# Graph attention with residual and norm: a new order of transfers, and PSUM emptied by another engine

**Profile.** How to read it: one execution, slowest core, us unless ns; L and a number is a source line. 1 busy time by engine, 2 the same in 40 slices (tenths; PEclk the granted TensorE clock), 3 DMA queues, 4 the chain that set the end, 5 groups by cost and what they waited for, 6 DMA issues and landing times.

```text
span 1213.4 us, 17299 instructions
## 1 busy us (share of the span) xinstructions
PE 1068.9 (88%) x5824; PEld 350.7 (29%) x5824; DVE 807.4 (67%) x1876; ACT 1065.0 (88%) x914; POOL 808.9 (67%) x702
## 2 busy tenths in 40 slices
PE   3688998989989899898999899898998989999974
PEld 2222333223323233223332233222332333332211
DVE  4767687666677676775876668767667757777501
ACT  2178999989989799898998899998998989999995
POOL 4373675955867748666768667596586775776565
PEclk9989999989999899999999999999999999999998
DMA  6692641636625455436445274163653453631200
GB/s 181 180 270 56 177 109 50 161 76 181 151 46 141 91 146 155 112 89 133 121 124 158 60 198 112 47 164 74 180 152 52 139 100 121 156 58 28 41 5 13
DMA packets 216744, 139.83 MB, mean 115 GB/s; under 512 B 197360, under 2 KB 198512, under 8 KB 216656
## 3 DMA queue, kind: packets, MB, share of 16 engines
q1 hardware_dynamic: 214112, 137.44, 45.2%
q10 hardware_dynamic: 2544, 1.29, 0.5%
HBM read 78.28 MB, written 3.07 MB: 67 GB/s over the span
## 4 chain that ended last, share of the span: by engine, by line
PE 45%; DVE 18%; issue 15%; ACT 10%; POOL 10%; ACTq 2%; DMA 1%; DVEq 0%; POOLq 0%
PE turn L801 14%; PE attended L828 11%; DVE masked_out L622 11%; PE scores L903 10%; ACT exps L586 7%; PE scores L901 6%; POOL exps L410 5%; DVE masked_out L631 2%; ACT exps L534 2%; POOL mask L403 2%; POOL normed L472 1%; ACTq L249 1%; DVE masked_out L609 1%; PE turn L769 1%; PE turn L761 1%
## 5 line engine op out<-in xcount | busy, mean ns | idle before, releaser
L410 POOL TENSOR_TENSOR exps<-exps,mask_t 128x1024 f32<-128x1024 f32 (+3 forms) x216 | 451.2, 2089 | 322.1 <-ACT exps L586 316.2
L586 ACT ACTIVATE exps<-scores 128x1024 f32<-128x1024 f32 (+3 forms) x576 | 560.8, 1024 | 87.7 <-PE scores L903 85.6
L622 DVE CUSTOM_DVE_ANT_0 masked_out<-turn,mask 128x1024 bf16<-128x1024 f32 (+1 forms) x368 | 449.6, 1222 | 166.0 <-PE turn L801 154.0
L534 ACT ACTIVATE exps<-exps 128x2048 f32<-128x2048 f32 (+3 forms) x288 | 546.1, 1897 | 3.7 <-POOL exps L410 1.0
L903 PE MATMUL scores<-q_stack,k_stack 108*128 108x512 bf16 (+3 forms) x1152 | 402.3, 380 | 38.5 <-issue 23.8
L801 PE MATMUL turn<-k_stack,q_stack 96*128 96x512 bf16 (+1 forms) x1128 | 367.4, 387 | 55.4 <-DVE halves L622 29.3
L828 PE MATMUL attended<-exps,values 128*32 128x512 f32 (+3 forms) x2304 | 303.3, 599 | 2.9 <-ACT exps L534 2.9
L631 DVE CUSTOM_DVE_ANT_0 masked_out<-turn,mask 128x476 bf16<-128x476 f32 (+1 forms) x368 | 238.7, 649 | 82.7 <-PE turn L801 79.7
L901 PE MATMUL scores<-mask_t,eye_b 128*128 128x512 bf16 (+1 forms) x720 | 274.1, 381 | 6.3 <-ACT exps L586 5.5
L801 PEld LDWEIGHTS turn<-k_stack,q_stack 96*128 96x128 bf16 (+1 forms) x1128 | 92.3, 100 | 364.8 <-DVE halves L622 153.9
L903 PEld LDWEIGHTS scores<-q_stack,k_stack 108*128 108x128 bf16 (+1 forms) x1152 | 110.1, 101 | 182.3 <-issue 47.5
(11 more groups left out here) (82 smaller groups left out, 380.5 us busy)
## 6 DMA issues: line engine op xcount, KB each, us to landing
adj_in<-in_adj_dram SPq DMA_DIRECT2D x88, 750.0 KB, 5.8
q_stack<-part SPq DMA_DIRECT2D x192, 46.9 KB, 2.1
k_stack<-part SPq DMA_DIRECT2D x168, 46.9 KB, 2.1
adj_in<-in_adj_dram SPq DMA_DIRECT2D x8, 468.8 KB
x_in<-in_x_dram SPq DMA_DIRECT2D x8, 352.0 KB
residual<-in_x_dram SPq DMA_DIRECT2D x16, 128.0 KB
out_dram<-normed SPq DMA_DIRECT2D x16, 128.0 KB
mask_t<-mask SPq DMA_TRANSPOSE x96, 4.2
```

What stands on the lines that cost most here:

```text
L410: gp.tensor_tensor(exps[m, g % EXPS, :, 0:n], exps[m, g % EXPS, :, 0:n], mask_t[m, k % 2, mt, 0:n].rearrange("m (a n) -> m a n", a=1).to_b ...
L534: act.activation(both, both, ACT.Exp, scale=SCALE).then_inc(probs_ready, 1)
L586: act.activation(exps[m, g % EXPS, :, 0:width(k)], scores[m, g % 2, :, 0:width(k)], ACT.Prelu, alpha=SLOPE).then_inc(leaky_by_act, 1)
L622: ve.tensor_tensor_reduce(out=masked_out[n, 0, 0:2 * CHUNK], in0=wide[n, :, :].rearrange("n b m -> n (b m)"), in1=mask[n, k % 2, t, 0:2 * ...
```

**Timings so far.**

| | before |
|---|---|
| time, median of 3 (lowest to highest) | 1215.17 us (1214.96 to 1216.49) |
| profiled execution: time, span | 1215.1 us, 1213.4 us |
| TensorE busy | 1068.9 us (88%) |
| ScalarE busy | 1065.0 us (88%) |
| VectorE busy | 807.4 us (67%) |
| GpSimd busy | 808.9 us (67%) |
| chain that ended last, by engine | PE 45%, DVE 18%, issue 15%, ACT 10%, POOL 10% |

**Reference program.**

```python
feats = jnp.einsum('bnf,hfo->bhno', h, kernel)
f_self = jnp.einsum('bnf,hfd->hbnd', h, attention_kernel)
f_other = jnp.einsum('bnf,hfd->hbdn', h, attention_kernel_2)
scores = jnp.einsum('hbnd,hbdm->hbnm', f_self, f_other)
masked = a[None] * scores
masked = jnp.where(masked >= 0, masked, 0.2 * masked) / jnp.sqrt(jnp.float32(ATT))
masked = masked + jnp.where(a[None] == 0, -1e9, 0.0)
attn = jax.nn.softmax(masked, axis=-1) * jnp.where(a[None] == 0, 0.0, 1.0)
node = jnp.einsum('bhnm,bhmo->bhno', jnp.transpose(attn, (1, 0, 2, 3)), feats)
node = jax.nn.relu(node + bias)
out = _layernorm(x + node.transpose(0, 2, 1, 3).reshape(-1, N, H * OUT))
```

**Modification.** VectorE copies the next graph's turned x, first parts and values out of PSUM, where ScalarE did; a first part is copied and subtracted in one go, at the slot of its product. `POOL_STEPS` is now by chunk of the graph: 9, 11 and 10 steps in place of 9 in each. SyncE loads the stacks of head 0, then the shift rows, the residual and the other heads' stacks, where it loaded the residual, heads 0 and 1, the shift rows and heads 2 and 3. At the start the adjacency tile 2 is loaded ahead of the stacks and tile 3 behind them, the early maxima go by three tiles a head in place of two, the first masks wait for the first graph's third parts, and head 0's loads of `k_stack` go in the order of their parts.

```diff
@@ -29,7 +29,8 @@
     LAG = 3
     ADJS = 4
 
-    POOL_STEPS = (0, 2, 4, 6, 8, 12, 14, 20, 22)
+    POOL_STEPS = ((0, 2, 4, 6, 8, 12, 14, 20, 22), (0, 2, 4, 6, 8, 10, 12, 15, 18, 20, 22),
+                  (0, 2, 4, 6, 8, 10, 12, 15, 20, 22))
 
     VE_STEPS = ()
     SLOTS = 3 * TILES
@@ -203,9 +204,9 @@
 
 
 
-        early_tops = [t * HEADS + h for h in range(HEADS) for t in range(2)] + list(range(2 * HEADS, CT * HEADS))
-        spare_pieces = {7: ("x_t", 0), 8: ("x_t", 1), 10: ("q_k", (0, 0)), 11: ("q_k", (0, 1)), 12: ("q_k", (1, 0)),
-                        13: ("q_k", (1, 1))}
+        early_tops = [t * HEADS + h for h in range(HEADS) for t in range(3)] + list(range(3 * HEADS, CT * HEADS))
+        spare_pieces = {9: ("x_t", 0), 10: ("x_t", 1), 11: ("q_k", (0, 0)), 12: ("q_k", (0, 1)), 13: ("q_k", (1, 0)),
+                        14: ("q_k", (1, 1))}
         spare_no = {piece: n + 1 for n, piece in enumerate(spare_pieces.values())}
         X_T_PIECES = ((0, 4), (4, 6))
 
@@ -231,7 +232,8 @@
 
         def pool_adds(k, u):
 
-            return len(POOL_STEPS) * k + sum(at <= u for at in POOL_STEPS)
+            return (sum(len(POOL_STEPS[i % CPG]) for i in range(k)) + sum(at <= u for at in POOL_STEPS[k % CPG])
+                    if k >= 0 else 0)
 
         def leaky_of(g):
 
@@ -307,16 +309,16 @@
                 load_adj(0, t)
             sp.wait_ge(first_full, 1)
             load_x(1)
+            load_adj(0, 2)
             sp.wait_ge(part1_ready, 2)
             for h in range(HEADS):
-                if h >= 2:
-                    load_adj(0, h)
                 for n in range(6):
                     if h == 0 and n == 3:
                         sp.wait_ge(part2_ready, 2)
                     if h == 0 and n == 5:
                         sp.wait_ge(part3_ready, 2)
                     load_q_rows(sp, 0, h, n)
+            load_adj(0, CT - 1)
             for t in range(CT):
                 sp.wait_ge(mask_ready, t + 1)
                 load_adj(1, t)
@@ -341,15 +343,15 @@
                     if k + 3 < CHUNKS:
                         sp.wait_ge(mask_ready, CT * (k + 2) + t + 1)
                         load_adj(k + 3, t)
+                if stacks:
+
+                    sp.wait_ge(part3_ready, g + 3)
+                    load_stacks(sp, g + 1, (0,))
+                if k + 1 < CHUNKS:
+                    load_shifts(k + 1)
                 load_residual(k)
                 if stacks:
-
-                    sp.wait_ge(part3_ready, g + 3)
-                    load_stacks(sp, g + 1, (0, 1))
-                if k + 1 < CHUNKS:
-                    load_shifts(k + 1)
-                if stacks:
-                    load_stacks(sp, g + 1, (2, 3))
+                    load_stacks(sp, g + 1, (1, 2, 3))
                 if k > 0:
                     store_chunk(k - 1)
                 if c == 0 and 2 <= g + 2 < GRAPHS:
@@ -475,6 +477,8 @@
 
             copy_own_head()
             gp.wait_ge(padded, 3)
+
+            gp.wait_ge(part3_ready, 2)
             for k in range(2):
                 for t in range(CT):
                     make_mask(k, t)
@@ -484,7 +488,7 @@
             for k in range(CHUNKS):
                 gp.wait_ge(mask_turned[k % 2], 16 * CT * (k // 2 + 1))
                 for u in range(STEPS):
-                    if u in POOL_STEPS:
+                    if u in POOL_STEPS[k % CPG]:
                         add_mask(k, u)
                     if u in MASK_AT and k + 2 < CHUNKS:
                         make_mask(k + 2, MASK_AT.index(u))
@@ -510,26 +514,12 @@
             act.dma_start(bias_row[:, :], bias.rearrange("a b h d -> (a b) (h d)").to_broadcast([TILE, F])
                           ).then_inc(bias_in, 16)
 
-            def empty_wide(kind, arg):
-                act.wait_ge(wide_full, use_no[kind, arg])
-                if kind == "x_t":
-                    act.copy(x_t[:, :, :].rearrange("f (b q) n -> f b (q n)", b=2),
-                             wide[:, :, 0:PAIRS * TILE]).then_inc(wide_read, 1)
-                elif kind == "q_k":
-                    act.copy(in_pairs(part1, arg[1]), pairs_in_turn).then_inc(part1_ready, 1)
-                elif kind == "values":
-                    for odd in range(2):
-                        last = act.copy(values[:, arg % 2, odd:TILES:2, :, 0:D],
-                                        wide[:, odd, 0:TILES // 2 * F].rearrange(
-                                            "p (q h d) -> p q h d", q=TILES // 2, h=HEADS))
-                    last.then_inc(wide_read, 1)
-
             def exp_pair(k, mt):
                 at, m = (STEPS * k + 2 * mt) % EXPS, slice(0, rows_of(mt))
                 both = exps[m, at:at + 2, :, 0:width(k)].rearrange("m g h n -> m (g h) n")
                 for u in (2 * mt, 2 * mt + 1):
                     act.wait_ge(*leaky_of(STEPS * k + u))
-                if 2 * mt in POOL_STEPS or 2 * mt + 1 in POOL_STEPS:
+                if 2 * mt in POOL_STEPS[k % CPG] or 2 * mt + 1 in POOL_STEPS[k % CPG]:
                     act.wait_ge(mask_added, pool_adds(k, 2 * mt + 1))
                 act.activation(both, both, ACT.Exp, scale=SCALE).then_inc(probs_ready, 1)
 
@@ -544,8 +534,9 @@
                 act.copy(part2[:, a * PADDED // 2:(a + 1) * PADDED // 2],
                          rest[:, a * PADDED // 2:(a + 1) * PADDED // 2]).then_inc(part2_ready, 1)
             act.wait_ge(part2_ready, 2)
-            act.wait_ge(part3_ready, 2)
-            for n in range(6):
+            for n in sorted(range(6), key=lambda n: parts_of_k[n]):
+                if parts_of_k[n] == 2:
+                    act.wait_ge(part3_ready, 2)
                 load_k_rows(act, 0, 0, n)
             act.wait_ge(first_full, 4)
             act.wait_ge(consts_gp, 7)
@@ -586,9 +577,6 @@
                         act.activation(exps[m, g % EXPS, :, 0:width(k)], scores[m, g % 2, :, 0:width(k)],
                                        ACT.Prelu, alpha=SLOPE).then_inc(leaky_by_act, 1)
                     if u % 2 == 1:
-                        for slot, kind, arg in uses[k]:
-                            if slot // 3 == u // 2 and kind in ("x_t", "q_k", "values"):
-                                empty_wide(kind, arg)
                         if g > 1:
                             exp_pair(k, u // 2 - 1) if u > 1 else exp_pair(k - 1, TILES - 1)
             exp_pair(CHUNKS - 1, TILES - 1)
@@ -652,7 +640,21 @@
                 ve.wait_ge(attended_done, TILES * (k + 1))
                 ve.tensor_copy(sums[:, 0:width(k)], attended[:, 0:width(k)]).then_inc(attended_free, 1)
 
-            def rest_of(g, a):
+            def empty_wide(kind, arg):
+                ve.wait_ge(wide_full, use_no[kind, arg])
+                if kind == "x_t":
+                    ve.tensor_copy(x_t[:, :, :].rearrange("f (b q) n -> f b (q n)", b=2),
+                                   wide[:, :, 0:PAIRS * TILE]).then_inc(wide_read, 1)
+                elif kind == "values":
+                    for odd in range(2):
+                        last = ve.tensor_copy(values[:, arg % 2, odd:TILES:2, :, 0:D],
+                                              wide[:, odd, 0:TILES // 2 * F].rearrange(
+                                                  "p (q h d) -> p q h d", q=TILES // 2, h=HEADS))
+                    last.then_inc(wide_read, 1)
+
+            def split_off(g, a):
+                ve.wait_ge(wide_full, use_no["q_k", (g, a)])
+                ve.tensor_copy(in_pairs(part1, a), pairs_in_turn).then_inc(part1_ready, 1)
                 ve.wait_ge(part1_ready, 2 * g + a + 1)
                 for odd in range(2):
                     last = ve.tensor_tensor(in_pairs(rest, a)[:, odd], pairs_in_turn[:, odd],
@@ -715,7 +717,7 @@
             ve.tensor_copy(halves[:, 0, 0], top[:, 0]).then_inc(top_ready, 1)
             shift_to_rows(0)
 
-            REST_AFTER, STATISTICS_AT = 2, 29
+            STATISTICS_AT = 29
             for k in range(CHUNKS):
                 for slot in range(SLOTS):
                     if slot % 3 < 2 and slot // 3 * 2 + slot % 3 in VE_STEPS:
@@ -733,8 +735,10 @@
                             finish(arg)
                         elif s == slot and kind == "shifts":
                             shift_to_rows(arg)
-                        elif s == slot - REST_AFTER and kind == "q_k":
-                            rest_of(*arg)
+                        elif s == slot and kind == "q_k":
+                            split_off(*arg)
+                        elif s == slot and kind in ("x_t", "values"):
+                            empty_wide(kind, arg)
                     if slot == STATISTICS_AT and k > 0:
                         statistics(k - 1)
             empty_attended(CHUNKS - 1)
@@ -897,11 +901,11 @@
                     for j in range(2):
                         h = 2 * pair + j
                         into = scores[0:rows, g % 2, j, 0:n]
-                        if u not in POOL_STEPS:
```

(3 more changed lines are left out.)

**After the run.** New time over old: 0.960, so faster.

| | before | after |
|---|---|---|
| time, median (lowest to highest) | 1215.40 us (1214.96 to 1216.49) | 1164.99 us (1163.93 to 1171.92) |
| profiled execution: time, span | 1215.1 us, 1213.4 us | 1171.9 us, 1170.2 us |
| TensorE, ScalarE busy | 1068.9, 1065.0 us | 1052.4, 1049.9 us |
| VectorE, GpSimd busy | 807.4, 808.9 us | 825.2, 861.8 us |

The ratio is 0.960 with a 95% interval of 0.9568 to 0.9631: 50 us faster.

What follows compares the result with a forecast made beforehand. ScalarE and TensorE were taken to bound the steady stretch together. The terms summed as 1215.2 - 22 - 5 - 10 + 4 = 1182 us; the forecast was 1180 us, range 1156 to 1204.

Steps and rivals of the forecast that it cites:

- The wait for the shift rows: TensorE's first scores, once a graph: shift rows issued roughly 8 us sooner cover six waits of about 4 us, -22 us.
- The start: Behind the last k_stack load: three tiles a head leave three fewer maxima, about 1.64 us each, -5 us.
- The copies and the mask products: ScalarE loses about 20 us of copies, TensorE 48 mask products; half counted as each also waits for the other, -10 us.
- The additions on GpSimd: Second and third chunks: 24 more additions of 2089 ns, a share of them delaying the exponentials, about +4 us.
- The way to the other side: Second and third chunks: exponentials wait for GpSimd, VectorE's copies hold PSUM banks, waits only move; about 1222 us, slower 0.06.

**Why the prediction came out as it did.**

**The main cause.** The 50 us come for the most part from when SyncE issues the load of the next chunk's shift rows. Before, that load stood behind the residual and 24 loads of the next graph's stacks, and six times TensorE sat idle for 3.5 to 4.9 us at the first scores of a graph's second chunk. With the new order alone in the kernel before, the time was 1180.2 us, 36.3 us less (ratio 0.9695, interval 0.9673 to 0.9716); with the old order put back into the changed kernel it was 1201.2 us. VectorE copies each chunk's result out of its PSUM bank once, early in the chunk behind it. From the first of these 24 copies to the last, where the start plays no part, the profiled executions took 1073.0 us before, 1038.9 with the new order alone and 1029.1 with the full change; with only the copies of x, first parts and values put back on ScalarE they took 1038.7. So of 43.9 us there 34.1 come from the order and 9.6 from those copies.

**The wait for the shift rows: right in place and cause, too small in price.** The prediction read the six waits from the profile and gave 22 us for them, their length less a margin. They were worth 36.3 us by the medians. Before, at the second of the six, the rows were made at 392.5 us and their load was issued at 402.5, 10 us later; now it is issued right when they are made (382.7 us). That covers the wait, as forecast (the prediction had counted about 8 us). What the term left out is what an idle stretch does to TensorE: in the 4.5 us behind each of the six waits its granted clock was 0.50 to 0.62 of full speed, 1.2 GHz for most of that stretch, so a product of 512 columns was followed by the next after 0.43 us in place of 0.22, and ScalarE was fed about half as fast. The stretches from one copy out of the result's bank to the next across these six boundaries fell by 37.8 us in sum, 14 more than the 23.8 us of waits. With the old order and TensorE kept busy by useless products in the wait, 1201.2 us became 1185.7 us, and the six stretches were 12.1 us shorter in sum, though the shift rows came as late as before. The Trainium skill's page "TensorE: Matmul & The Clock Gate" states in its part 1 that TensorE's default is the throttled state and that activity releases it; the traces agree in the main, with a granted clock of 1.00 in the busy chunk and 0.50 behind a wait of 3.78 us. The length of a wait alone does not tell: with the old order put back, the clock was down behind a wait of 2.75 us and still up behind one of 3.39 us.

**The start: 5 us forecast, between none and 4.5 seen.** The prediction held that with three tiles a head only seven maxima stay behind the last stack load, each 1.64 us of VectorE's time. The loads did come sooner (TensorE waited for them four times, 17.7 us in all, before, and once, 10.1 us, after), and VectorE took ten maxima almost without a gap from 24.87 us on. But in the profiled execution of the changed kernel TensorE was at half clock among the last maxima: three products took 1.43 us, where before they took 0.81 there, and a piece of the next graph's factors 1.64 in place of 0.91. A maximum and a piece need 2.9 us of TensorE so, more than VectorE's 1.72, and the main loop began at 64.22 us, against 63.61 before. The timelines of before and of after, a late maximum and the main loop's first scores:

```profile
45.71 0.81 PE L801 MATMUL turn<-k_stack,q_stack 96*128 96x512 bf16 x3 [0.88 <-DVE top L609]
...
63.61 1.01 PE L903 MATMUL scores<-q_stack,k_stack 108*128 108x512 bf16 x2 [3.65 <-DMA q_stack<-shift_rows]
```

```profile
45.25 1.43 PE L805 MATMUL turn<-k_stack,q_stack 96*128 96x512 bf16 x3
...
64.22 1.01 PE L907 MATMUL scores<-q_stack,k_stack 108*128 108x512 bf16 x2 [3.65 <-DMA q_stack<-shift_rows]
```

In other executions with the changed start the clock rose near 43 us and the main loop began at 59.1 to 60.6 us. The failed step is to count maxima by VectorE's time alone. That the 7 us by which the profiled execution is above the median lie for the most part there is likely from these starts, and not shown: the faster executions have no trace. What makes the clock rise near 43 us in one execution and not in another stays open.

**The copies and the mask products, together forecast at 10 us.** Near in size, wrong in the parts. Taking the copies from ScalarE was worth 13.7 us by the medians (with them put back the changed kernel took 1177.7 us) and 9.6 us between the first and the last copy out of the result's bank. The prediction's halving of some 20 us was a guess, and that it came out near is in part luck: the single durations of the copies add up to 20.7 us, ScalarE's busy time differs by 15.2 us only, and the 48 mask products that the same term counted showed no worth. With them and the additions as before, the time was 1168.3 us, an interval that overlaps the change's. In a steady graph of after ScalarE is busy for 130.1 of 135.9 us.

**The additions on GpSimd, forecast to cost 4 us by delaying the exponentials.** This step failed: ScalarE's exponentials waited for GpSimd's additions 1.0 us in all before and 1.2 us after, and with nine additions in every chunk the time was not lower. Two of the stretches from a graph's second chunk into its third were 45.7 and 46.0 us in the profiled execution, where others are 44.6. In both TensorE's clock had fallen early in the stretch, and GpSimd comes onto the chain that ended last some 25 us later; that its added work lengthens them is not shown. The way to the other side, GpSimd as the bound of the second and third chunks and waits that only move, did not come about: TensorE's waits for VectorE's maxima at the next chunk's raw scores were 29.3 us before and 27.2 us after.

**The sum.** The terms gave 1182 us, the forecast was 1180, measured were 1165. Of the 15 us between, 14 are the term of the wait, taken for its length alone: 22 us forecast, 36.3 measured. The other misses go both ways and in part cancel: the start up to 5 us less than forecast, the copies up to 4 us more, the additions' 4 us of cost absent. The terms were measured in separate runs, whose medians mix the two lengths of the start, and do not add up to the microsecond.

**What to carry to other kernels.**

A wait of an engine at the head of a dense stretch can cost more than its length: read the granted clock and the durations of the same product in the microseconds behind the wait, and add the difference; here six waits of 23.8 us cost 37.8. On a queue that issues in order, a small load that the next stage begins with belongs ahead of the many loads that are wanted a stage later; the time at which its source was ready, against its issue, shows what the queue costs, here 10 us. And where two engines share a stage, count the stage for each of them at the clock that the rows of that stretch show.

**What the runs showed of the hardware.**

- With the old order put back into the changed kernel, one wait of 3.39 us left TensorE's clock at full speed, and one of 2.75 us did not. In that kernel and in the one before, the half clock behind the eleven waits that lowered it cost about 2 to 3 us each beside their length.
- The clock also fell with no such wait. In the profiled execution of after TensorE was idle for at most 0.8 us at a time from 537 to 547 us, and yet its granted clock is 0.57 from 546 to 550 us; it fell toward the end of 24 small products of 64 columns. In the graph before, at the same place in the work, it stayed at 1.00. Timeline and windows of after (in a window the granted clock is the third number from the end):

```profile
545.20 1.70 PE L773 MATMUL turn<-w_values,x_t 64*128 64x64 f32 x24 [0.79 <-DVE halves L610]
547.23 0.63 PE L907 MATMUL scores<-q_stack,k_stack 108*128 108x512 bf16 x1 [0.33 <-issue]
```

```profile
546.00:550.00 4.00, 3.67 (x25) 1.34 (x24) 1.02 (x2) 2.74 (x4) 3.92 (x3) 0.57 1.11 133
410.20:414.20 4.00, 3.84 (x30) 1.72 (x30) 1.63 (x4) 3.73 (x4) 3.95 (x2) 1.00 1.20 218
```

- In the profiled execution of after the granted clock is given as 1.00 from 24 to 57 us, while three products of 512 columns take 1.43 us there and 0.81 us at full speed. The durations decide; in a run where the record does show the half clock in that stretch, with the old order put back on SyncE, it is 0.50 and the products take the same 1.43 us. The windows of after and of that run:

```profile
44.00:57.00 13.00, 11.49 (x20) 2.80 (x19) 7.73 (x9) 3.44 (x8) 0.00 (x0) 1.00 0.21 38
```

```profile
44.00:57.00 13.00, 12.49 (x22) 3.13 (x20) 7.80 (x10) 3.44 (x8) 0.00 (x0) 0.50 0.18 34
```

- In two executions of kernels that differ only far behind the start, the clock rose at 43 us in one and not before 64 us in the other.
